# Register loads in blocks of 24, a combine stage shared out anew, and a rearranged beginning

## What was changed

- `AT_ONCE` goes from 18 to 24, and the first block of each table is read before the waits and additions that precede the expert stage.
- The warming matmuls before that stage are 66 instead of 44 and no longer wait for `last_rows`.
- In the combine ScalarE multiplies both results of four tiles by their shares, VectorE adds them in two wide additions and takes gain and residual over from GpSimd. `results` is laid out so that a partition's four rows of a group are adjacent (2 KB instead of 512 B).
- The first load of x takes four tiles instead of two. Six later constants move from ScalarE's queue to SyncE's, at k = 0. ScalarE runs one small activation before the first tile.
- `shift_b1` for experts 0 to 3 runs inside the tail of phase 0.

```diff
-AT_ONCE = 18
+AT_ONCE = 24
-        X_TILES = (0, 2, 8, NT)
+        X_TILES = (0, 4, 8, NT)
@@ sync
-                if phase == 0 and k == -3:
+                if phase == 0 and k == -2:
                     x_tiles(1)
...
                     if p == 0:
+                        sp.dma_start(w_t[:, 4:8, :], t["weights"][:, 4:8, :]).then_inc(late_in, 16)
+                        sp.dma_start(rows[:, 2:6, :], t["rows"][2:6, :].unsqueeze(0).broadcast_to([P, 4, D])).then_inc(late_in, 16)
+                        sp.dma_start(shapes[:, EARLY:], t["shapes"][:, EARLY:]).then_inc(late_in, 16)
+                        sp.dma_start(bias_g[:, :], t["gate_b"].unsqueeze(0).broadcast_to([P, N_EXP])).then_inc(late_in, 16)
+                        sp.dma_start(gate_t[:, :], t["gate_w"]).then_inc(late_in, 16)
+                        sp.dma_start(b2_wide[:, :, :], t["b2"].unsqueeze(0).broadcast_to([P, N_EXP, D])).then_inc(const2_in, 16)
                         x_tiles(2)
...
+            load_rows(0)
             for n in range(4):
                 sp.wait_ge(packed_out[n], 2 * 16 * NT // 4)
...
-                    if p % AT_ONCE == 0:
+                    if p > 0 and p % AT_ONCE == 0:
+                        load_rows(p)
...
-            r_v = results[NM * P:, :].rearrange("(c n p) d -> p c n d", c=TOP, p=P)
+            r_v = results[NM * P:, :].rearrange("(c g p n) d -> c g p n d", c=TOP, p=P, n=COMBINE)
@@ scalar
+            act.wait_ge(zero_ready, 1)
+            nc.scalar.activation(first_act[:, :], zero_tile[:, 0:1], ACT.Identity, bias=zero_tile[:, 0:1], scale=zero_tile[:, 0:1])
...
+            def shared(g):
+                act.wait_ge(got_in[g % 4], 2 * 16 * (g // 4 + 1))
+                for c in range(TOP):
+                    for n in range(COMBINE):
+                        a, p = got[g % 4][:, c, n, :], g * COMBINE + n
+                        line = nc.scalar.activation(a, a, ACT.Copy, scale=share[:, c, p:p + 1])
+                    line.then_inc(moe["z_part"], 1)
+
+            shared(0)
+            shared(1)
             for g in range(NT // COMBINE):
                 act.wait_ge(moe["z_shift"], g + 1)
                 for n in range(COMBINE):
                     z = x_all[:, g * COMBINE + n, 0, 0:D]
                     rs = rs_z[:, g % 2, n, :]
                     nc.scalar.activation(z, z, ACT.Identity, bias=rs[:, 2:3], scale=rs[:, 1:2]).then_inc(moe["z_norm"], 1)
+                if g + 2 < NT // COMBINE:
+                    shared(g + 2)
@@ gpsimd
-                if g >= 1:
-                    z = x_all[:, (g - 1) * COMBINE:g * COMBINE, 0, 0:D]
-                    pool.wait_ge(moe["z_norm"], COMBINE * g)
-                    nc.gpsimd.tensor_tensor(z, z, ln2[:, 0:1, :].broadcast_to([P, COMBINE, D]), ALU.mult).then_inc(moe["z_gain"], 1)
-                    pool.wait_ge(moe["z_gain"], g)
-                    pool.wait_ge(moe["x1_added"], 4)
-                    nc.gpsimd.tensor_tensor(z, z, src_all[:, (g - 1) * COMBINE:g * COMBINE, :], ALU.add).then_inc(moe["o_done"], 1)
@@ vector
+                if phase == 0 and k in (NT + 2, NT + 3):
+                    add_b1([k - NT - 2])
...
+            def scale_and_add(g):
+                z = x_all[:, g * COMBINE:(g + 1) * COMBINE, 0, 0:D]
+                dve.wait_ge(moe["z_norm"], COMBINE * (g + 1))
+                v.tensor_tensor(z, z, ln2[:, 0:1, :].broadcast_to([P, COMBINE, D]), ALU.mult).then_inc(moe["z_gain"], 1)
+                dve.wait_ge(moe["z_gain"], g + 1)
+                v.tensor_tensor(z, z, src_all[:, g * COMBINE:(g + 1) * COMBINE, :], ALU.add).then_inc(moe["o_done"], 1)
...
-                for p in tiles:
-                    v.scalar_tensor_tensor(out=x_all[:, p, 0, 0:D], in0=got[g % 4][:, 0, p % COMBINE, :], scalar=share[:, 0, p:p + 1], in1=x_all[:, p, 0, 0:D],
-                                           op0=ALU.mult, op1=ALU.add).then_inc(moe["z_part"], 1)
...
+                for c in range(TOP):
+                    dve.wait_ge(moe["z_part"], TOP * g + c + 1)
+                    if c:
+                        dve.wait_ge(moe["z_ready"], TOP * g + c)
+                    v.tensor_tensor(z, z, got[g % 4][:, c, :, :], ALU.add).then_inc(moe["z_ready"], 1)
                 if g >= 1:
                     shift(g - 1)
...
+                if g >= 1:
+                    scale_and_add(g - 1)
             shift(NT // COMBINE - 1)
+            scale_and_add(NT // COMBINE - 1)
@@ tensor
+                if phase == 0 and k in (NT + 1, NT + 2):
+                    shift_b1(range(2 * (k - NT) - 2, 2 * (k - NT)))
+                if phase == 0 and k in (NT - 1, NT):
+                    keep_warm(ps_y, 3)
 
             run_attention(0, step)
-            shift_b1()
+            shift_b1(range(4, N_EXP))
...
-            pe.wait_ge(moe["last_rows"], 1)
-            keep_warm(ps_s, 44)
             experts = {}
+            load_experts(mybir.EngineType.PE, 0, experts)
+            keep_warm(ps_s, 66)
@@ kernel
-        part[:, None] + (NM + _np.arange(TOP * NT)) * P, part[:, None] + _np.arange(NM) * P)
+        NM * P + (_np.arange(TOP * NT) // COMBINE * P + part[:, None]) * COMBINE + _np.arange(TOP * NT) % COMBINE, part[:, None] + _np.arange(NM) * P)
```

More of the change, by code:

```diff
@@ L89, in build @@
         warm = sb("warm", [P, P])
+        first_act = sb("first_act", [P, 1])
         ones = sb("ones", [P, P], BF16)
@@ L182, in build @@
         att = {n: sem(n) for n in names}
-        names = ("w_hi_ready w_lo_ready b1_done b1_ready ln1_b_ready x_gain x_gain_last last_rows x_beta counted route_exp route tiles_known "
+        names = ("w_hi_ready w_lo_ready b1_done b1_ready ln1_b_ready x_gain x_gain_last x_beta counted route_exp route tiles_known "
                  "xt_done xhi_ready xlo_ready h_done hb_ready ht_done hhi_ready hlo_ready yy_done yo_ready "
-                 "yb_ready place_ready at_ready x1_added z_part z_ready z_stats z_mv z_var z_rstd z_shift z_norm z_gain o_done last_gain last_done").split()
+                 "yb_ready place_ready at_ready x1_added z_part z_ready z_stats z_mv z_var z_rstd z_shift z_norm z_gain o_done").split()
         moe = {n: sem(n) for n in names}
@@ L232, in load_experts @@
         def load_experts(engine, k, experts):
-            if 0 <= k < NM and k % AT_ONCE == 0:
+            if 0 <= k < NM:
                 values = load_values(engine, expert_of, k, min(AT_ONCE, NM - k), N_EXP - 1,
@@ L321, in _, with load_rows @@
                 sp.dma_start(packed[bass.ds(after[e], P), :], zero_tile[:, :]).then_inc(blanked, 16)
+            row = {}
+            def load_rows(p):
+                values = load_values(mybir.EngineType.SP, row_of, p, min(AT_ONCE, NM - p), (N_EXP * REGION + SPARE * P) - P, row_range)
+                row.update((p + n, value) for n, value in enumerate(values))
+            load_rows(0)
             for n in range(4):
@@ L325, in _ @@
             sp.wait_ge(blanked, 16 * (1 + N_EXP))
-            row = {}
             def expert_step(k):
@@ L330, in expert_step @@
                 if 0 <= p < NM:
-                    if p % AT_ONCE == 0:
-                        count = min(AT_ONCE, NM - p)
-                        values = load_values(mybir.EngineType.SP, row_of, p, count, (N_EXP * REGION + SPARE * P) - P, row_range)
-                        row.update((p + n, value) for n, value in enumerate(values))
+                    if p > 0 and p % AT_ONCE == 0:
+                        load_rows(p)
                     if p >= 4:
@@ L350, in results_in @@
                 for c in range(TOP):
-                    sp.dma_start(got[g % 4][:, c, :, :], r_v[:, c, g * COMBINE:(g + 1) * COMBINE, :]).then_inc(got_in[g % 4], 16)
+                    sp.dma_start(got[g % 4][:, c, :, :], r_v[c, g]).then_inc(got_in[g % 4], 16)
             for g in range(4):
@@ L356, in _ @@
                 if g + 4 < NT // COMBINE:
-                    sp.wait_ge(moe["z_ready"], COMBINE * (g + 1))
+                    sp.wait_ge(moe["z_ready"], TOP * (g + 1))
                     results_in(g + 4)
[L359 to L362, removed]
+                sp.wait_ge(moe["o_done"], g + 1)
                 for c in range(2):
@@ L545, in step @@
                     pool.wait_ge(moe["route"], (q - q % 4) * (ROUTE // 4) + ROUTE)
-                    if q == NT - 4:
-                        pool.sem_inc(moe["last_rows"], 1)
                     for c in range(TOP):
@@ L690, in routing, with add_b1 @@
                         route_choice(k % 4 - 2, n, q)
+            def add_b1(experts):
+                for e in experts:
+                    if e == 0:
+                        dve.wait_ge(const2_in, 16 * (NT + 1))
+                    dve.wait_ge(moe["b1_done"], e + 1)
+                    v.tensor_tensor(b1_wide[:, e, :], b1_shift(e), b1_wide[:, e, :], ALU.add).then_inc(moe["b1_ready"], 1)
             def step(k, phase):
@@ L807, in step @@
                 routing(2, k, phase)
+                if phase == 0 and k in (NT + 2, NT + 3):
```

(32 more changed lines are left out.)

## The computation

```python
x = x + xattn(layernorm(x), ctx, ctx)           # 16 heads of 8, scores - decay * |i - j|
# ffn(src = layernorm(x)):
q, k, v = split(src @ in_proj_w.T + in_proj_b)  # 16 heads of 8
x1 = ln(src + attention(q, k, v) @ out_w.T + out_b, ln1_g, ln1_b)
probs = softmax(x1 @ gate_w.T + gate_b)         # 8 experts
topv, topi = top_k(probs, 2); topv /= sum(topv)
for e in range(8):
    moe += combine[:, e] * (relu(x1 @ w1[e].T + b1[e]) @ w2[e].T + b2[e])   # hidden width 512
return x + ln(x1 + moe, ln2_g, ln2_b)
```

## The kernel as it stood

| what | us |
|---|---|
| time, median of 3 (range) | 627.97 (627.53 to 629.39) |
| profiled execution, time / span | 633.31 / 631.5 |
| busy PE / DVE / ACT / POOL | 515.7 / 507.2 / 369.5 / 336.6 |
| ACT's constants issued, five of them `late_in` | 0.73 to 7.1 |
| second load of x lands, first `xn` starts | 10.4, 11.00 |
| first `bias_rows` matmul, first scores | 18.29, 18.83 |
| `shift_b1` and its additions | 178.95 to 187.75 |
| scatter of rows by GpSimd ends in flight | 397.5 |
| `keep_warm(ps_s, 44)` | 380.42 to 392.78 |
| granted clock 395 to 400, 400 to 405, 405 to 410, 410 to 415 | 0.55, 0.50, 0.59, 1.00 of full |
| steady step of one tile in the expert stage | 2.17 |
| combine, first VectorE work to last | 584.01 to 624.65 |

### Profiler output for the unedited kernel

One profiled execution on the slowest core, in us unless ns is written; L12 is line 12 of the kernel. 1 busy time (PEld: TensorE's weight loads), 2 busy tenths in 40 slices (PEclk: granted clock), 3 DMA queues, 4 the chain that ended last, 5 costly groups with the idle time before them and its releaser, 6 DMA issues.

```text
span 631.5 us, 18280 instructions
## 1 busy us (share of the span) xinstructions
PE 515.7 (82%) x6112; PEld 429.9 (68%) x6112; DVE 507.2 (80%) x1433; ACT 369.5 (59%) x816; POOL 336.6 (53%) x431
## 2 busy tenths in 40 slices
PE   7899999999788999999999617499799997994000
PEld 7677777777666777777777517398699896993000
DVE  2799889988656888899999678299599896994993
ACT  2699899998615888888887510144244443451232
POOL 3398898898820121267555878344244443343583
PEclk9999999999869999999999857599799999998555
DMA  5802333333210000011111162122122221122642
GB/s 161 198 23 72 83 87 87 83 85 89 80 50 1 2 16 15 19 45 44 44 37 40 60 192 72 34 57 60 35 64 61 58 63 52 52 60 75 167 123 61
DMA packets 60826, 42.68 MB, mean 68 GB/s; under 512 B 7504, under 2 KB 56784, under 8 KB 60736
## 3 DMA queue, kind: packets, MB, share of 16 engines
q1 hardware_dynamic: 54844, 31.06, 18.9%
q0 software_dynamic: 4320, 8.89, 4.3%
q10 hardware_dynamic: 1572, 1.56, 0.8%
HBM read 23.22 MB, written 14.07 MB: 59 GB/s over the span
## 4 chain that ended last, share of the span: by engine, by line
PE 41%; DVE 8%; ACT 8%; issue 5%; DMA 4%; POOL 3%; SPq 1%; ACTq 0%; DVEq 0%; POOLq 0%
PE ps_s L992 5%; PE ps_pt L1087 5%; PE ps_pt L1163 5%; ACT prob L420 4%; PE ps_s L1153 3%; PE ps_o L1179 3%; PE ps_y L1179 3%; PE ps_s L1154 3%; PE ps_s L1155 2%; POOL packed L549 2%; DVE x_all L939 2%; PE ps_o L1178 2%; PE ps_y L1178 2%; DMA xs<-packed 2%; ACT tok_t L408 2%
## 5 line engine op out<-in xcount | busy, mean ns | idle before, releaser
L579 POOL DMA_INDIRECT results<-probt,xs_place x71 | 68.0, 958 | 108.3 <-DVE probt L918 101.7
L549 POOL DMA_INDIRECT packed<-x_all,slot_u x64 | 67.4, 1053 | 50.4 <-DMA x_all<-x_all 34.7
L1087 PE MATMUL ps_pt<-shapes,prob 128*128 128x128 f32 x512 | 79.3, 279 | 9.3 <-ACT prob L420 7.0
L1070 PE MATMUL ps_o<-vb,probt 128*64 128x18 f32 x2048 | 72.1, 213 | 4.3 <-ACT probt L388 2.8
L481 ACT ACTIVATE h_hi<-ps_pt 128x512 fp32r<-128x512 f32 x71 | 42.4, 597 | 54.3 <-PE ps_pt L1163 54.3
L475 ACT ACTIVATE x_hi<-ps_in,columns 128x128 fp32r<-128x128 f32 x71 | 32.5, 457 | 71.0 <-PE ps_in L1144 71.0
L1070 PEld LDWEIGHTS ps_o<-vb,probt 128*64 128x64 f32 x2048 | 65.7, 139 | 10.9 <-ACT probt L388 5.2
L420 ACT ACTIVATE prob<-prob 128x1024 f32<-128x1024 f32 x64 | 67.9, 1061 | 8.4 <-POOL prob L557 8.2
L557 POOL TENSOR_TENSOR prob<-prob,neg_max 128x1024 f32<-128x1024 f32 x32 | 60.8, 1901 | 20.5 <-DVE neg_max L796 20.5
L992 PE MATMUL ps_s<-kx,q_sb 64*64 64x256 f32 x1024 | 70.0, 389 | 1.1 <-DVE prob L799 1.1
L388 ACT ACTIVATE probt<-ps_pt 128x1024 f32<-128x1024 f32 x64 | 65.5, 1024 | 9.2 <-PE ps_pt L1087 7.8
(11 more groups left out here) (174 smaller groups left out, 1351.7 us busy)
## 6 DMA issues: line engine op xcount, KB each, us to landing
xs<-packed SPq DMA_DIRECT2D x71, 64.5 KB, 1.8
w_given<-in_expert_w SPq DMA_DIRECT2D x32, 128.0 KB, 2.3
ctx_in<-in_ctx SPq DMA_DIRECT2D x32, 64.0 KB, 3.0
b_wide<-in_b SPq DMA_DIRECT2D x32, 64.0 KB, 3.1
scratch<-res SPq DMA_DIRECT2D x32, 64.0 KB, 2.4
x_all<-x_all SPq DMA_DIRECT2D x32, 64.0 KB, 1.8
src_all<-scratch SPq DMA_DIRECT2D x8, 256.0 KB, 6.8
prob<-results SPq DMA_DIRECT2D x8, 256.0 KB, 3.9
```

Of the source, the lines that this page charges most:

```text
L549: nc.gpsimd.indirect_dma_start(out=packed, out_offset=bass.IndirectOffsetOnAxis(ap=slot_u[:, c, q:q + 1], axis=0), in_=x_all[:, q, c, :], ...
L579: nc.gpsimd.indirect_dma_start(out=results, out_offset=bass.IndirectOffsetOnAxis(ap=xs_place[:, p % 4, :], axis=0), in_=y_sb[:, p % 4, :], ...
L1070: m = nc.tensor.matmul(ps_o[64 * b:64 * b + 64, h * VW:(h + 1) * VW], probt[:, p % 2, h, 64 * b:64 * b + 64], vb[:, p % V_RING, b, h, :, : ...
L1087: m = nc.tensor.transpose(ps_pt[:, h * P:(h + 1) * P], prob[:, p % 2, 2 * h:2 * h + 2, :], ident[:, :])
```

## Expected

Three stages were said to matter, with the matmul chain setting the expert stage's time at 2.17 us a tile, interrupted by register loads. Sum: 628 - 11 - 3 + 4 - 1.5 - 1 - 2, about 613.5 us, range 605 to 622.

## Measured

The kernel now needs 2.4% less time.

| | before | changed |
|---|---|---|
| time, median of 4 (range) | 628.26 (627.53 to 629.39) | 616.08 (614.90 to 616.65) |
| ratio, 95% interval | | 0.9764 (0.9737 to 0.9792) |
| span of the profiled execution | 631.5 | 613.8 |
| both again, later, on one chip, medians | 631.2 | 618.66, ratio 0.9795 (0.9763 to 0.9828) |
| spans of the profiled executions there | 630.1 | 617.6 |

The account below looks back on a forecast made before the run.

Parts of the forecast that it names:

- Register loads: Expert stage: three reloads cost about 7.1, 1.1 and 5.8 us through alignment; blocks of 24 leave some 3 us, minus 11.
- Way into the expert stage: Before the expert stage: first load ahead of the last scatter saves 1.4 us, 22 more warming turns about 2; minus 3.
- Combine: Combine stage: a group takes 5.0 to 5.9 us instead of 4.7, plus 4 us in all, against 1.5 us won.
- Loads in 2 KB runs: Combine stage: loads of results in longer runs win 1.5 us.
- Beginning: Kernel start: x arrives earlier, but the matmul for the bias rows waits for constants issued later; minus 1 us.
- Half of the b1 matmuls moved ahead: Attention's tail: moving half of the b1 matmuls into it saves 2 of its 9 us.
- The strongest way to the other side: Expert stage: loads stay dear at 24 numbers, about 14 us; combine takes 8 us more; about 631 us; slower 0.08.

## Looking back

### Why the prediction was right

The forecast was 613.5 us, within 605 to 622; measured were 616.1 us. Its main term was right in mechanism and nearly in size, and three smaller ones were off; that the sum came out within 3 us owes something to luck, since their misses partly cancelled.

**Register loads, forecast minus 11.** This is the main cause of the outcome: the expert stage gave 9.8 of 12.5 us in the later pair of traces (13.1 of 17.7 in the first). In the expert stage PE, VectorE and SyncE each read a table of tile numbers into registers. With blocks of 18 the second and fourth read began 72 and 216 bytes into the table and took 3.7 and 3.6 us on SyncE, against 1.4 us for those at 0 and 144; the engines stood, and the granted clock fell from 1.00 to 0.83 and 0.78 around the second read. The forecast read this as alignment. With only the block size of the old kernel set to 20, as many reads but all at multiples of 16 bytes, the kernel gained 10.8 us by the medians (ratio 0.9838), and with 24 it gained 10.0 us (0.9859), while the whole change gained 12.2 to 12.5 us by the medians (ratios 0.9764 and 0.9795). With the changed kernel's tables moved by eight bytes and nothing else, its 24 numbers took 5.06 us on SyncE instead of 1.43, and the time rose to 635.6 us, above the kernel before. The block's size as such matters little. The Trainium skill, page "Runtime: NRT & Kernel Launch", section "Instruction fetch mechanics", puts a register load by TENSOR_LOAD at about 200 ns per register, even in bulk; it speaks of the registers that the runtime loads, where the tables here lie in SBUF. The traces come to that figure for badly placed reads (5.06 us for 24 numbers is 0.21 us each) and not for well placed ones (1.43 us for 24 is 0.06 us each), and there the measurement decides.

**Way into the expert stage, forecast minus 3.** Here the forecast counted SyncE's first read, taken ahead of the last scatter of token rows, and 22 more warming turns. Measured from that scatter to the first tile's transposition of h: 10.9 us before, 8.1 and 8.6 us after, so minus 2.3 to 2.8. The read ahead of the last scatter took 1.4 us off SyncE's path, but the first tile's transposition started only 0.8 to 1.4 us sooner after the scatter; the other 1.4 us lie between the first transposition of x and that of h (5.0 us before, then 3.5 and 3.6), where the granted clock was now 1.00 instead of about 0.50 and PE's own read was already done; the two weren't separated. The turns are, if anything, a few too many: in the first trace the first rows had landed some 0.7 us before PE was free of them (an estimate from their issue at 395.66 us, 1.8 us under way, and the tile's start at 398.2 us).

**Combine, forecast plus 4 and minus 1.5.** The step that failed is the size of the loss. The forecast put eight products on ScalarE beside four normalisations, at 0.3 to 0.4 us for a product in a row and 5.0 to 5.9 us for a group. The products took 0.30 us each, the cheap end, and a group 4.82 us, below the lowest forecast and 0.1 more than before. Through the products that stand ahead of the first addition the stage was 1.0 to 1.7 us longer to its last instruction, and 1.8 to 1.9 us shorter behind it; why it was shorter there wasn't isolated. With the old sharing put back the kernel stood at the same ratio (0.9800 against 0.9795). The forecast left out the end behind the last instruction altogether. Loads in 2 KB runs, the forecast's minus 1.5, brought nothing that shows: from the last scatter of results to the first use of them passed 6.1 to 6.5 us in four traces with the old layout, and 6.4 us with the new layout and the old sharing.

**Beginning, forecast minus 1.** ScalarE's first normalised x started at 7.89 us instead of 11.00, but the first scores only at 17.2 and 18.5 us instead of 18.8 and 19.3: minus 0.9 to 1.6. As forecast, the first bias matmul waited for late constants (2.1 us idle until they landed). But it didn't last. The first attention's last scores came at 162.3 and 166.4 us against 163.7 and 164.7, and the second's last scores, over four traces with the old beginning and four with the new one, at 343.8 to 345.9 and at 343.7 to 347.8 us. The executions differ by more than the gain.

**Half of the b1 matmuls moved ahead, forecast minus 2.** This step failed. The forecast priced the matmuls and not what else the next stage waits for: in the changed kernel PE finished them at 181.5 us and then waited 3.8 us for the rows that the first attention hands over by DMA. The timeline of the kernel before, where the second attention starts right behind the b1 work:

```profile
187.95 0.33 PE L1032 MATMUL ps_y<-shapes,src_all 128*128 128x128 f32 x1 [0.92 <-DVE earlier_b L815]
...
188.11 0.84 PE L961 MATMUL ps_o<-warm 128*128 128x128 f32 x6
```

The same place in the changed kernel:

```profile
185.26 0.45 PE L1053 MATMUL ps_y<-shapes,src_all 128*128 128x128 f32 x1 [3.76 <-DMA src_all<-res]
...
185.50 1.50 PE L980 MATMUL ps_o<-warm 128*128 128x128 f32 x6
```

After that wait the three warming turns take 1.50 us, against 0.84 before. A window of the kernel before from about that point on:

```profile
187.00:193.00 6.00, 4.87 (x43) 3.99 (x43) 2.47 (x6) 2.36 (x8) 1.36 (x3) 1.00 0.01 3
```

And of the changed kernel:

```profile
185.00:191.00 6.00, 5.29 (x40) 4.75 (x41) 1.50 (x2) 2.08 (x7) 1.36 (x3) 0.72 0.00 0
```

The granted clock there was 1.00 before and 0.72 after. So the move did bring something and lost it again: from the last scores of the first attention to the first transposition of the second passed 23.3 to 24.2 us in four traces with the old order and 22.1 to 23.0 us in four with the new one, but from there to the first scores 5.5 to 5.6 us and then 6.5 to 7.4 us. Together that is 29.5 and 29.7 us in the changed kernel, as before (29.7 and 29.5).

Forecast were 14.5 us in sum, measured 12.2, and 12.5 in the later pair of traces. In that pair the stages account for the 2.0 us between: the reads gave 9.8 us instead of 11 and the way into the expert stage 2.8 instead of 3; everything before it, where the beginning and the b1 matmuls should have brought 3, was 0.9 us longer; the combine with the end gained 0.8 us where a net loss of 2.5 was forecast. That is 1.2, 0.2 and 3.9 us too little against 3.3 us too much. The strongest way to the other side, dear reads that stay dear, did not occur.

### What to carry to other kernels

When a recurring instruction is dear in some places and cheap in others with the same work, list what differs between the places, the start address among them, before anything is moved; one constant here (20 or 24 instead of 18) was worth 10 to 11 of the 12.2 to 12.5 us by the medians. Let blocks that are read into registers begin at multiples of 16 bytes and hold a multiple of four numbers, and count from where the table itself begins in memory: moving the table by eight bytes undid the gain. Before work is moved out of a gap between two stages, look at what else ends there: here a transfer landed 3.8 us after the moved work was done, the matrix engine stood idle, and its granted clock fell to 0.72, which took back what the move had gained.

### What the hardware showed unexpectedly

The durations of SyncE's loads from the table of rows fit one rule: where the start is a multiple of 16 bytes, four numbers cost 0.23 us together and each left over 0.21 us. From 24 and 20 numbers (1.43 and 1.20 us) come 0.23 us for four and 0.05 us fixed; that gives 1.39 us for 18 (1.40 measured), 1.83 for 23 (1.84) and 1.14 for 11 (1.17). So 20 numbers are read faster than 18. A start 8 bytes off makes every number cost 0.21 us, also those that a split into two single ones and fours would have caught (5.06 us for 24). Starts 4 or 12 bytes off weren't tried. Eight numbers of another table, `ends`, took 0.74 to 0.76 us in every trace, where the rule gives 0.51, so for shorter loads and other tables the rule isn't shown. Such a read also costs more than its length in the pipeline: 24 dear numbers took 5.7 us on PE, and around the second read the tiles' steps were 5.0, 7.0 and 3.1 us instead of 2.17 each, 8.5 us in excess.

Traces of the same code differ by as much as a small term: up to the issue of the last scatter of token rows four traces with the old code took 393.6 to 396.1 us and four with the new code 390.3 to 397.0 us.
